# Attention steps of a two-layer kernel: the output is turned into bank 7 at the end of a step and split at the head of the next, and the maxima are turned ahead of the turning back

## What was changed

The turning of the output moves from bank 2 to bank 7 and from the middle of step b+2 to the end of step b+1. Its split (ScalarE, then VectorE) moves from behind the exponentials and the reductions to the head of step b+2. Its guards change with the bank: it now waits for all exponentials of the step, and the turned scores wait for the low part. The turning of the maxima (`lows_turned`) moves from the end of TensorE's step to ahead of the turning back, and their copy on ScalarE to directly behind the exponentials, ahead of the copies of the made projections. VectorE's division (`output`) moves ahead of the first made projection. No instruction of computing is added or removed.

```diff
--- before.py
+++ after.py
@@ -638,13 +638,15 @@
 
                 def output_high(b):
                     act.wait_ge(a["oT"], b + 1)
-                    nc.scalar.activation(oT_hi[:, b % 2].rearrange("p k t -> p (k t)"), bank[2][:, 0:KT * P],
+                    nc.scalar.activation(oT_hi[:, b % 2].rearrange("p k t -> p (k t)"), bank[7][:, 0:KT * P],
                                          ACT.Copy).then_inc(a["ohi"], 1)
 
                 def attend():
                     context_high(1)
                     low_copy(0)
                     for b in range(B + 2):
+                        if b >= 2:
+                            output_high(b - 2)
                         if b < B:
                             exponential(b, 0)
                             exponential(b, 1)
@@ -653,8 +655,8 @@
                         if b < B:
                             exponential(b, 2)
                             exponential(b, 3)
-                        if b >= 2:
-                            output_high(b - 2)
+                        if b + 1 < B:
+                            low_copy(b + 1)
                         made, before = build_at(b), build_at(b - 1) if b else None
                         for item in before[1:] if before and l == 0 else ():
                             if item not in (V0, V1):
@@ -664,8 +666,6 @@
                                 unit_out(made[0], item)
                         if b in (2, 5):
                             context_high(2 + b // 4)
-                        if b + 1 < B:
-                            low_copy(b + 1)
 
                 if l == 0:
                     ln_act(0)
@@ -1061,7 +1061,7 @@
 
                 def output_low(b):
                     dve.wait_ge(a["ohi"], b + 1)
-                    nc.vector.tensor_tensor(oT_lo[:, b % 2].rearrange("p k t -> p (k t)"), bank[2][:, 0:KT * P],
+                    nc.vector.tensor_tensor(oT_lo[:, b % 2].rearrange("p k t -> p (k t)"), bank[7][:, 0:KT * P],
                                             oT_hi[:, b % 2].rearrange("p k t -> p (k t)").bitcast(F32),
                                             ALU.subtract).then_inc(a["olo"], 1)
 
@@ -1073,15 +1073,15 @@
                 def attend():
                     lowest(0)
                     for b in range(B + 2):
+                        if b >= 2:
+                            output_low(b - 2)
                         if b + 1 < B:
                             lowest(b + 1)
-                        if b >= 2:
-                            output_low(b - 2)
                         made = build_at(b)
+                        if 1 <= b <= B:
+                            output(b - 1)
                         if made:
                             made_item(made[0], made[1])
-                        if 1 <= b <= B:
-                            output(b - 1)
                         if b >= 2:
                             residual(b - 2)
                         if made:
@@ -1334,8 +1334,6 @@
                         pe.wait_ge(a["lowcopy"], b)
                     if b >= 3:
                         pe.wait_ge(a["o"], b - 2)
-                    if b >= 4:
-                        pe.wait_ge(a["olo"], b - 3)
                     cols = slice(S * c, S * (c + 1))
                     for u in range(KT):
                         for h in range(2):
@@ -1358,6 +1356,8 @@
                     n, c = divmod(b, BLK)
                     if b >= 1:
                         pe.wait_ge(a["exp"], NG * b)
+                    if b >= 2:
+                        pe.wait_ge(a["olo"], b - 1)
                     if b >= 3:
                         pe.wait_ge(a["xadd"], b - 2)
                     made = build_at(b - 1) if b else None
@@ -1423,13 +1423,12 @@
                 def output_turned(b):
 
                     pe.wait_ge(a["o"], b + 1)
+                    pe.wait_ge(a["exp"], NG * min(b + 2, B))
                     if b >= 1:
                         pe.wait_ge(a["olo"], b)
-                    if b + 3 < B:
-                        pe.wait_ge(a["max"], NG * (b + 3) + 3)
                     for k in range(KT):
                         src = o_sb[:, b % 2, 8 * k:8 * (k + 1), :].rearrange("p h d -> p (h d)")
-                        last = nc.tensor.transpose(bank[2][:, P * k:P * (k + 1)], src, ident[:])
+                        last = nc.tensor.transpose(bank[7][:, P * k:P * (k + 1)], src, ident[:])
                     last.then_inc(a["oT"], 1)
 
                 def projected(b):
@@ -1455,11 +1454,11 @@
                             scores_turned(b)
                         if 1 <= b <= B:
                             weighed(b - 1)
-                        if b >= 2:
-                            output_turned(b - 2)
                         if made:
                             pe.wait_ge(a["exp"], NG * b + 1)
                             make_item(made[0], made[1])
+                        if b + 1 < B:
+                            lows_turned(b + 1)
                         if 1 <= b <= B:
                             turned_back(b - 1)
                         if b >= 2:
@@ -1467,8 +1466,8 @@
                         if made:
                             pe.wait_ge(a["exp"], NG * b + 2)
                             make_item(made[0], made[2])
-                        if b + 1 < B:
-                            lows_turned(b + 1)
+                        if 1 <= b <= B:
+                            output_turned(b - 1)
 
                 if l == 0:
                     pe.wait_ge(s_ident, 16)
```

## The computation

```python
x = x + _L0_xattn_ref(_layernorm(x), ctx_1024, ctx_1024, ...)          # with rotary positions
x = x + _L0_ffn_ref(_layernorm(x), ...)
x = x + _L1_xattn_ref(_layernorm(x), ctx_1024, mask_BxS2_ff1, ...)     # with a padding mask
x = x + _L1_ffn_ref(_layernorm(x), ...)

# either attention, B = 16, S = 128, E = 256, H = D = 16, float32
q, k, v = query @ Wq.T + bq, key @ Wk.T + bk, value @ Wv.T + bv
scores = einsum('bhsd,bhtd->bhst', q, k) / sqrt(D)
attn = softmax(scores)
out = einsum('bhst,bhtd->bhsd', attn, v).transpose(0, 2, 1, 3).reshape(B, S, E)
return out @ Wo.T + bo
```

## The kernel as it stood

| | |
|---|---|
| time, median of 3 runs | 1102.36 us (1101.25 to 1111.09) |
| profiled execution: its time, its span | 1111.49 us, 1109.6 us |
| mean granted clock of TensorE | 0.927 |
| busy share of TensorE, VectorE, ScalarE | 84%, 61%, 43% |
| first attention, from its first turned scores to its last residual sum | 61.91 to 219.56 us |
| second attention, likewise | 599.81 to 765.59 us |
| start of the scores, first attention, steps without made projections | 175.95, 184.11, 193.79 us |
| the same, second attention | 709.70, 719.60, 729.63, 739.65 us |
| start of the first exponential, first attention, steps with two made projections | 130.60, 140.19, 149.78 us; 160.00 for the one behind |
| the same, second attention | 630.18, 639.99, 649.77 us |
| wait of TensorE (L1177) for the low part L1064, 60 to 230 us | 12.8 us in 14 times |

### Its profile

The page is one execution under the profiler, slowest core; times in us unless marked ns, Lnnn a source line. Parts: engine busy times, 40 slices in busy tenths (PEclk is TensorE's granted clock), DMA queues, the critical chain, the costliest instruction groups (busy, mean ns, idle before and its releaser), DMA issues.

```text
span 1109.6 us, 21972 instructions
## 1 busy us (share of the span) xinstructions
PE 934.6 (84%) x8517; PEld 817.2 (74%) x8517; DVE 672.6 (61%) x1398; ACT 471.9 (43%) x790; POOL 321.8 (29%) x262
## 2 busy tenths in 40 slices
PE   2687887769969999999746888776989999999996
PEld 2566666547859999999635777664678888888885
DVE  5765564367546777777473444344686666767665
ACT  5242443363316766676453443434522232222221
POOL 2630210041754676666530000002011212212210
PEclk9899998879979999999867999987999999999998
DMA  3309400011236988888430000001000000001002
GB/s 130 92 21 228 108 2 2 10 53 54 94 124 193 236 237 228 228 226 226 91 113 20 21 2 2 2 2 43 15 15 29 29 14 28 18 24 28 14 0 76
DMA packets 46066, 85.47 MB, mean 77 GB/s; under 512 B 6192, under 2 KB 33072, under 8 KB 45872
## 3 DMA queue, kind: packets, MB, share of 16 engines
q0 software_dynamic: 14784, 46.44, 15.6%
q1 hardware_dynamic: 31216, 38.09, 12.2%
HBM read 63.73 MB, written 20.79 MB: 76 GB/s over the span
## 4 chain that ended last, share of the span: by engine, by line
PE 60%; ACT 16%; DVE 12%; issue 5%; POOL 4%; DMA 3%; DVEq 0%; POOLq 0%; ACTq 0%
PE bank L1177 33%; PE bank L1213 8%; ACT prob L632 6%; PE bank L1272 5%; PE bank L1345 4%; PE bank L1370 3%; PE bank L1376 3%; POOL sorted_x L399 2%; ACT xn L512 2%; DMA w_raw<-in_fw,w_idx 2%; ACT o_turned L637 1%; DVE oT_lo L1064 1%; DVE shift L752 1%; PE bank L1409 1%; DVE hid_lo L963 1%
## 5 line engine op out<-in xcount | busy, mean ns | idle before, releaser
L356 POOL TENSOR_TENSOR w_hi<-w_raw,zero_col 128x768 fp32r<-128x768 f32 (+1 forms) x20 | 32.0, 1598 | 408.2 <-PE bank L1213 234.7
L1177 PE MATMUL bank<-xT_hi,w_hi 128*128 128x512 f32 x352 | 139.7, 397 | 2.2 <-DVE hid L955 2.2
L1177 PE MATMUL bank<-xT_lo,w_hi 128*128 128x512 f32 x352 | 139.7, 397 | 0.0
L1177 PE MATMUL bank<-xT_hi,w_lo 128*128 128x512 f32 x352 | 139.4, 396 | 0.0
L942 DVE SCALAR_TENSOR_TENSOR xres<-bank,gate,xres 128x256 f32<-128x256 f32 x320 | 132.7, 476 | 1.1 <-PE bank L1213 1.1
L955 DVE TENSOR_TENSOR hid<-bank,act_sb 128x512 f32<-128x512 f32 x88 | 60.9, 692 | 107.2 <-ACT act_sb L581 106.9
L581 ACT ACTIVATE act_sb<-bank 128x512 f32<-128x512 f32 x88 | 52.6, 598 | 168.9 <-PE bank L1177 168.9
L1049 DVE TENSOR_REDUCE low_col<-bank 128x4 f32<-128x512 f32 x128 | 79.4, 683 | 64.8 <-PE bank L1351 44.3
L1177 PE MATMUL bank<-xsT_hi,w_hi 128*128 128x256 f32 x368 | 106.8, 290 | 2.3 <-DVE xsT_lo L909 1.5
L1213 PE MATMUL bank<-w_hi,hid_hi 128*128 128x256 f32 x352 | 100.2, 285 | 6.3 <-DVE hid_lo L963 6.2
L1177 PE MATMUL bank<-xsT_hi,w_lo 128*128 128x256 f32 x368 | 103.6, 282 | 0.0
(11 more groups left out here) (199 smaller groups left out, 2316.2 us busy)
## 6 DMA issues: line engine op xcount, KB each, us to landing
w_raw<-in_fw SPq DMA_DIRECT2D x18, 384.0 KB, 3.1
sorted_x<-empty_row SPq DMA_DIRECT2D x2, 2967.0 KB, 23.2
xs<-sorted_x SPq DMA_DIRECT2D x23, 258.0 KB, 3.3
ctx_raw<-in_ctxT SPq DMA_DIRECT2D x8, 512.0 KB, 4.3
summed<-empty_row SPq DMA_DIRECT2D x1, 2304.0 KB, 30.8
xres<-in_x SPq DMA_DIRECT2D x4, 512.0 KB, 5.4
aw_raw<-in_aw SPq DMA_DIRECT2D x8, 256.0 KB, 5.4
xn_all<-summed SPq DMA_DIRECT2D x4, 512.0 KB, 5.5
```

The lines of the kernel that those rows point to most:

```text
L1177: last = nc.tensor.matmul(dst, lh, rh, start=(i == 0), stop=(i == len(pairs) - 1))
```

## Timing with the edit

Change in run time: -3.9%.

| | before | after |
|---|---|---|
| time, median (range) | 1103.84 us (1101.25 to 1111.09, 4 runs) | 1061.76 us (1058.84 to 1066.38, 4 runs) |
| profiled execution: its time, its span | 1111.49, 1109.6 us | 1060.74, 1058.8 us |
| mean granted clock of TensorE | 0.927 | 0.946 |
| first attention, step 1 to the first statistics behind it | 61.91 to 219.56: 157.7 us | 61.48 to 199.73: 138.3 us |
| second attention, step 0 to the same | 599.81 to 765.60: 165.8 us | 581.05 to 713.86: 132.8 us |

The ratio of the times is 0.9613 (95% interval 0.9554 to 0.9671): 3.9% faster, some 42 us. The profiled executions differ by 50.8 us, as the one of before is the slowest of its kernel; so the traces have some 9 us more to explain than the medians. ("Step n" starts here with the turned scores of batch n.

The account below looks back on a forecast made before the run. The prediction took a ring of waits, not a full engine, to bound the step where the change acts. Savings of 30 us from cutting it and about 6 us from the clock led to 1066 us, between 1051 and 1084.

Parts of the forecast that it names:

- a step without made projections loses about 1.5 us: Both attentions: with split and maxima off the chain, some 0.7 us stand behind the last exponential instead of 2.24.
- which were to lose 0.6: Two steps of the first attention: query copies on ScalarE delay the split, so each saves only about 0.6 us.
- the ring gives about 30 us in all: Both attentions: savings from the shorter chain of waits, over steps with and without made projections, sum to 30 us.
- steps with two made queries or keys stay near 10.2 us: First attention: VectorE's rotary work, in a ring with division and low part, keeps these steps near 10.2 us.
- those with values lose 0.5: First attention: steps that make value projections get about 0.5 us shorter.
- its nine steps with made projections gain about 2 us: First attention: steps with made projections save about 2 us in all.
- made steps of the second attention gain 9 us: Second attention, nine steps: TensorE's own work of about 8.7 us against 9.6 to 9.8 saves about 9 us.
- a better clock brings back about 6 us: TensorE: fewer gaps bring back part of the scores' slowdown (2.09 us instead of 1.17), about 6 us by estimate.
- The way to a slower kernel: Low part behind made work delays turned scores 2 us in each of 18 steps: about 1114 us; slower, chance 0.06.

## Looking back

### Why the prediction was right, and which of its terms were not

**The main cause of the gain is a shorter chain of waits in each step, above all because the split of the output left it.** Call the closed chain that leads from one step's scores to the next step's its ring. Before, the high part of the output (0.28 us), its low part (0.43) and the projection (0.99) stood in it one behind the other between the last exponential and the next scores, and then the turning (0.12) and the copy (0.29) of the maxima. After, only the rest of the projection and the turning of the output are left behind the last exponential, and the split runs under the scores. A step without made projections went from 8.16 us to 6.79. With the split moved and the maxima left in their old place it took 7.19, with only the maxima moved 7.60: 0.97 us and 0.56 less than before. The two add up to 1.53 where both together save 1.37; the difference lies in the products of the two scores, which take 2.13 us together with the whole change and 1.97 with only the maxima moved. Why was not tried.

In the whole kernel the same order holds: with only the maxima moved the ratio to the kernel before was 0.9761, with everything but the maxima moved 0.9676, with both 0.9613. In the traces the two attentions became 30, 37 and 52 us shorter. These savings hold clock that came back as well. A kernel with the old ring and the waits of TensorE filled by thrown-away transposes had a full clock in the last stretches and a ratio of 0.9798. Against it, the shorter ring is worth 27 us by the traces (table) and some 20 us by the difference of the ratios; the rest of the 42 us, 15 to 22 us, is left to the clock. So the two are not far apart. The change got the full clock without extra work, having taken most of TensorE's waits away.

**Point by point.** All stretches below go from the turned scores of step 1 (first attention) or step 0 (second) to the statistics behind the attention. "Clock kept" is the kernel before with thrown-away transposes in TensorE's waits: a step without made projections takes 8.14 us there against 8.16 before, and the clock is full from step 10 on. "Made" steps are those in which two projections for a later group of batches are made.

| | before | clock kept | change |
|---|---|---|---|
| first attention, to step 10 | 96.0 us | 87.8 us | 90.5 us |
| first, step 10 to the statistics | 61.7 | 54.5 | 47.7 |
| second attention, to step 10 | 102.4 | 101.5 | 86.7 |
| second, step 10 to the statistics | 63.3 | 54.4 | 46.1 |
| sum | 323.4 | 298.2 | 271.1 |

- *That a step without made projections loses about 1.5 us.* Right: it lost 1.37 in the first attention, and 0.8 us are left behind the last exponential (179.28 to 180.08) where 0.7 was forecast. Of the two steps in which the first attention copies queries, which were to lose 0.6, one did nearly so: step 10 takes 8.99 us against 9.42 with the clock kept. The other became longer: step 6 takes 10.13 us against 9.41, at a granted clock of 0.83 against 1.00. All steps without made projections together gained 6.0 us in the first attention (8.7 forecast) and 10.6 in the second (10.5 forecast).
- *That the ring gives about 30 us in all.* Right in size: with the clock kept the two attentions take 298.2 us and with the change 271.1, so the shorter ring gave 27 us, or 20 by the ratios. How it is shared out was wrong. The forecast was 10.7 us in the first attention and 19.5 in the second; the measured is 4.0 and 23.1.
- *That steps with two made queries or keys stay near 10.2 us in the first attention, those with values lose 0.5, and its nine steps with made projections gain about 2 us.* This step failed. From step 1 to step 10 the made steps became 2.0 us longer than with the clock kept. Those with two queries take 10.49, 10.80 and 10.80 us against 8.94, 9.94 and 9.93, and those with values lose only 0.15 to 0.45. Part of it may be clock, as that was 0.96 in this stretch against 1.00. The term that was mis-sized is VectorE's ring. The change puts the division ahead of the first rotary work, and the division waits for the turning back: VectorE sits idle for 2.93 us in such a step, the last 0.6 us of them with the first made projection done. Then the division, both rotary works, the residual sum and the low part follow in one row, and the low part now guards the turned scores. With only the division put back behind the first made projection, the rotary work starts 4.55 us behind the turned scores in place of 5.86, these steps take 9.93 to 10.14 us, the stretch up to step 10 takes 85.9 us where the change has 90.5 and the kept clock 87.8, and the kernel took 1055.80 us. So without the earlier division the made steps gain 1.9 us on the kept clock, about what was forecast.
- *That made steps of the second attention gain 9 us.* Under-sized: 12.5 us (the 14.8 of the table less the 2.3 of step 6, which makes none). The forecast took TensorE's work of 8.7 us as the floor, and the plain ones of these steps do sit there (8.60 and 8.86 us against 9.8). What it left out are the copies of keys, queries and context on ScalarE, up to 1.45 us for two, that stood ahead of the copy of the maxima before and now stand behind it: step 9, with two query projections, takes 9.33 us against 10.97 with the clock kept. How much of the rest these copies make was not tried apart.
- *That a better clock brings back about 6 us.* Under-sized by more than half. The scores took 1.5 to 2.1 us instead of 1.17 in most of the last steps, and the granted clock from step 10 on was 0.86 and 0.84. With the waits filled the clock there was 1.00 and the attentions were 25.3 us shorter. Two pauses of the execution before, 3.9 and 1.5 us, are in this, so about 20 us are left to the clock; against the median of before it may be less, as that profiled execution lies 8 us above it. The change has 1.00 in the same stretches without any extra work. What TensorE did ahead of the drops was to wait 1.2 us of a step for the low part, about 0.4 for the copy of the maxima and 0.5 for that of the output; after the change the wait for the copy of the output is left, at 0.6 us of a shorter step.
- *The way to a slower kernel, the low part behind made work holding up the turned scores.* The mechanism is real, if smaller than the 2 us in each of 18 steps that it was priced at: the turned scores wait for the low part 8 times, 10.9 us in all, in the first attention. The time given for it, 1114 us, was mis-added: 36 us lost against 30 gained on 1102 is 1108 us, and 1114 only if the clock costs another 6. The waits table of the kernel after has it (engine, line, what it waited for, total us, times, longest):

```profile
DVE rden L1056 <- PE bank L1419: 43.4, 16, 4.7
...
PE bank L1370 <- DVE oT_lo L1064: 10.9, 8, 2.6
```

It is largest in the first attention, where VectorE has 2.2 us of rotary work for each made query or key. In the second the same wait is 4.3 us in 4 times. Here as in the chain, the low part is only the last link of a row that starts with the division.

The total came out at 1061.76 us for a forecast of 1066, but partly by offsets, which is luck: the ring gave less than forecast (20 to 27 us for 30), with the first attention short by 6.7 us and the second over by 3.6, and the clock gave clearly more than its 6.

On the clock, the Trainium skill, page "TensorE: Matmul & The Clock Gate", section "HAM oscillation — how this bites in real kernels", tells of loops whose waits make TensorE's clock fall again and again. The traces agree that the clock falls again and again in a loop with waits, here with waits of 1.2 us at most, for other engines: in the last steps the same 32 products take 1.17 and 2.09 us in neighbouring steps before, and 1.17 in all of them after. The same page, section "Part 4: PE-mode transpose", has it that a transpose "doesn't count as PE-busy the same way" and that the full clock doesn't engage for it. Here the measurement decides otherwise for waits filled between other products: transposes of an f32 identity were added to the kernel before, and from step 10 on the granted clock rose from 0.86 to 1.00 and from 0.84 to 1.00. The records call them MATMUL, so whether they are of the mode that the page means is not shown.

### What to carry to other kernels

Follow the chain around one step and ask which links read operands that could have been made a step earlier; moving their preparation under other work was worth 0.97 us of a step here. See to it that the new guard doesn't stand behind a long row on another engine. Check each kind of step by itself: the same reordering saved 1.4 us in one kind and cost 0.9 in another, as an in-order engine was made to wait for a late operand (the turning back) ahead of work that was ready. And price TensorE's waits twice, once for their own length and once for the half clock behind them; a run with thrown-away products in the waits tells the two apart, as far as these products don't delay the chain themselves.

### What the runs showed that was not expected

Extra work made the kernel faster: 324 more matmuls on TensorE, none of whose results is read, took the kernel from 1111.18 us to 1088.32 (ratio 0.9798, 0.9762 to 0.9834).

The execution profiled before has two pauses of TensorE for which the profile shows no wait, in the middle of a run of equal matmuls, 3.93 us and 1.46 us long, while two large fills of DRAM buffers (2967 and 2304 KB) kept the DMA engines at a share of 1.10. Timeline of the first:

```profile
92.98 13.40 SPq L306 DMA_DIRECT2D summed<-empty_row  x1
...
93.16 0.62 PE L1409 MATMUL bank<-prob,v_full 128*32 128x128 f32 x10
...
97.71 0.86 PE L1409 MATMUL bank<-prob,v_full 128*32 128x128 f32 x22 [3.93 <-issue]
```

The same fills run in the profiled execution of the change and of all four experiments, at a DMA share of 0.92 to 1.04 from 88.5 to 107.5 us, and none of them has such a pause in its attentions. So the fills alone do not make one; that they have a part in it fits the times but is not shown, and the cause stays open. Nor is it settled how much of the spread of the kernel before (1098 to 1114 us over two chips) they make.
